# Router logits with the gate held and the activations moving, in an attention and expert kernel

**Profiler page.** One profiled execution on the slowest core, in us unless ns is written; L12 is line 12 of the kernel. 1 busy time (PEld: TensorE's weight loads), 2 busy tenths in 40 slices (PEclk: granted clock), 3 DMA queues, 4 the chain that ended last, 5 costly groups with the idle time before them and its releaser, 6 DMA issues. The chain is left out here.

```text
span 2210.5 us, 57976 instructions
## 1 busy us (share of the span) xinstructions
PE 2088.9 (94%) x16512; PEld 2009.9 (91%) x16512; DVE 1865.3 (84%) x6129; ACT 1676.9 (76%) x4795; POOL 1401.8 (63%) x2094
## 2 busy tenths in 40 slices
PE   7999999999999999999999999999899998888984
PEld 6999999999999998999999998999799898888884
DVE  7999999999999999999999999999864446666687
ACT  6989888888888988888898888889655554444531
POOL 4555655565555555888778877876656646666656
PEclk9999999999999999999999999999899999999997
DMA  7777777777777766876666666666688878888897
GB/s 206 184 185 190 184 178 189 178 182 187 184 186 185 182 173 164 223 188 173 174 180 175 176 166 163 176 175 167 217 265 271 272 240 277 280 277 277 264 323 240
DMA packets 262128, 457.32 MB, mean 207 GB/s; under 512 B 36544, under 2 KB 148672, under 8 KB 261824
## 3 DMA queue, kind: packets, MB, share of 16 engines
q1 hardware_dynamic: 237248, 386.48, 63.3%
q0 software_dynamic: 24576, 67.14, 9.6%
HBM read 141.00 MB, written 144.70 MB: 129 GB/s over the span
## 5 line engine op out<-in xcount | busy, mean ns | idle before, releaser
L792 POOL TENSOR_SCALAR E<-E,rinv 128x256 f32<-128x256 f32 x1024 | 479.6, 479 | 469.4 <-DVE rinv L1105 464.7
L980 ACT ACTIVATE E<-E,negmax 128x256 f32<-128x256 f32 x1024 | 509.0, 502 | 6.4 <-DVE negmax L1130 6.4
L1130 DVE CUSTOM_DVE_ANT_0 E<-pS,m_in 128x256 f32<-128x256 f32 x1024 | 387.4, 416 | 33.9 <-PE pS L889 29.9
L1149 DVE TENSOR_TENSOR PT_lo<-pT,PT_hi 128x512 fp32r<-128x512 f32 x512 | 350.6, 685 | 28.2 <-ACT PT_hi L998 24.2
L1602 POOL DMA_INDIRECT block<-expert_rows,slot x256 | 248.6, 971 | 168.8 <-remote 61.1
L998 ACT ACTIVATE PT_hi<-pT 128x512 fp32r<-128x512 f32 x512 | 304.9, 596 | 9.9 <-PE pT L899 0.7
L899 PE MATMUL pT<-ident,E 128*128 128x128 f32 x2048 | 307.0, 272 | 0.5 <-POOL E L792 0.5
L912 PE MATMUL pV<-PT_hi,V 128*128 128x256 f32 x1024 | 287.6, 303 | 6.4 <-DVE PT_lo L1149 6.4
L964 ACT ACTIVATE qk_sp<-pj 128x256 fp32r<-128x256 f32 x512 | 196.4, 384 | 110.1 <-PE pj L87 95.1
L888 PE MATMUL pS<-qk_st 128*128 128x256 f32 x1024 | 269.2, 284 | 8.9 <-DMA qk_st<-qk_sp 8.7
L889 PE MATMUL pS<-qk_st,qk_sp 128*128 128x256 f32 x1024 | 266.4, 282 | 0.0
(11 more groups left out here) (265 smaller groups left out, 6886.7 us busy)
## 6 DMA issues: line engine op xcount, KB each, us to landing
qk_st<-qk_sp SPq DMA_DIRECT2D x512, 192.0 KB
qk_st<-qk_sp SPq DMA_DIRECT2D x512, 128.0 KB
sorted_rows<-qk_st SPq DMA_DIRECT2D x152, 256.0 KB, 3.5
xg<-sorted_rows SPq DMA_DIRECT2D x76, 512.0 KB
expert_rows<-block SPq DMA_DIRECT2D x76, 512.0 KB
acc<-x_plus_attention SPq DMA_DIRECT2D x35, 256.0 KB
x_in<-in_x SPq DMA_DIRECT2D x32, 256.0 KB
c_in<-in_ctxT SPq DMA_DIRECT2D x32, 256.0 KB
```

What stands on the lines that cost most here:

```text
L792: last = pool.tensor_scalar(e[:, t, :], e[:, t, :], rinv[:, r, t:t + 1], 1.0, ALU.mult, ALU.mult)
L980: last = act.activation(E[r][:, t, :], E[r][:, t, :], ACT.Exp, bias=negmax[:, r, t:t + 1], scale=-1.0, accum_out=rowsum[:, r, t:t + 1])
L1130: last = dve.tensor_tensor_reduce(out=E[r][:, t, :], in0=pS[g % 2][:, t, :], in1=m_in.tile(b)[:, t, :], scale=-1.0, scalar=BIG, op0=ALU.ad ...
L1149: dve.tensor_tensor(lo[:, :, :], pT[n % 2][:, :, :], f32(hi[:, :, :]), ALU.subtract).then_inc(s_ptlo, 1)
```

**Starting point.**

- median of 3 runs: 2210.7 us (2207.07 to 2214.01)
- profiled execution: 2212.34 us, span 2210.5 us
- PE busy: 2088.9 us, 94%
- DVE busy: 1865.3 us, 84%
- ACT busy: 1676.9 us, 76%
- 150 to 700 us: PE, DVE, ACT busy: 546.70, 515.54, 489.69 us of 550
- 700 to 1250 us: PE, DVE, ACT busy: 542.89, 516.02, 480.93 us of 550
- 1600 to 2210 us: PE, DVE, ACT busy: 532.55, 383.28, 289.65 us of 610

**Reference program.**

```python
x = x + xattn(layernorm(x), ctx, ctx, mask, Wq, Wk, Wv, Wo, 16)
xt = layernorm(x).reshape(-1, 256)
scores = sigmoid(xt @ gate_w.T)               # gate_w: 16 x 256
_, idx = top_k(scores + gate_b, 4)
w = take(scores, idx); w = 2.5 * w / sum(w)
y = sum over the chosen e of w_e * (silu(xt @ w1_e.T) * (xt @ w3_e.T)) @ w2_e.T
y = y + shared_expert(xt)
return x + y
```

**Patch.** The logits of a batch were eight products, with 128 tokens of `xrT` as the stationary operand and the 32 columns of the gate's two parts moving, and VectorE added the two parts straight from PSUM. Now the gate is held, its 32 columns four times side by side (128 columns), and 256 tokens of `xrT` move through it: four products, with the logits lying across the partitions. VectorE copies for each of the two tiles of tokens the 32 partitions that belong to it into `lgT`, which is the buffer of `rowcol`; after two batches one transpose (`lt`) turns the four tiles back, and one reduction adds their parts. The logits move from step 7 to step 5, the transpose stands at step 7 of every second batch. Two small scratch buffers of the router now share the place of others.

```diff
@@ -186,8 +186,8 @@
         self.pos = sb("pos", [P, most + 1, N_EXPERTS])
         self.over, self.need = sb("over", [P, N_EXPERTS]), sb("need", [P, N_EXPERTS])
         self.scan = [sb(f"scan{n}", [P, N_EXPERTS]) for n in range(2)]
-        self.before = sb("before", [P, N_EXPERTS])
-        self.done, self.passed = sb("done", [P, N_EXPERTS]), sb("passed", [P, 1])
+        self.before = self.scan[0]
+        self.done, self.passed = self.over, sb("passed", [P, 1])
         self.s_exp, self.s_mask = sem("exp"), sem("mask")
         self.s_weight, self.s_ended, self.s_slot = sem("weight"), sem("ended"), sem("slot")
         self.s_chain = sem("chain")
...
@@ -387,10 +387,10 @@
 
     WO_STEPS = (14, H, H + 6, H + 8)
 
-    BN2_STEPS, AG2_STEP, XN2_STEP, XN_OUT_STEP, RT_STEP, LG_STEP = (10, 11), 12, 13, 0, 2, 7
+    BN2_STEPS, AG2_STEP, XN2_STEP, XN_OUT_STEP, RT_STEP, LG_STEP, LT_STEP = (10, 11), 12, 13, 0, 2, 5, 7
 
     router = shared.router
-    SET_FROM = [(SET_BATCHES * s + SET_BATCHES + 1) * H + LG_STEP + 1 for s in range(SETS - 1)]
+    SET_FROM = [(SET_BATCHES * s + SET_BATCHES + 1) * H + LT_STEP + 1 for s in range(SETS - 1)]
     RANK_STEP = 10
     RANKS_AT = [(GROUP_START[g + 1] + 2) * H + RANK_STEP for g in range(EARLY_GROUPS)]
     SCATTER_STEPS = 1.5
...
@@ -494,8 +494,12 @@
         xn2 = shared.rows.tiles[:2]
         xrT = pair_of("xrT", [P, NK, S])
         sv = Ring(sb, sem, "sv", 2, [P, NT, D], F32)
-        gate = sb("gate_parts", [P, NK, 2 * N_EXPERTS], F32R)
+        COPIES = P // (2 * N_EXPERTS)
+        gate = sb("gate_parts", [P, NK, COPIES, 2 * N_EXPERTS], F32R)
+
         rowcol = sb("rowcol", [P, P])
+        lgT = rowcol
+        assert COPIES == SET_TILES
         st62, mv2 = sb("st62", [P, NT, 6]), sb("mv2", [P, NT, 2])
         veps2, rstd2 = sb("veps2", [P, NT]), sb("rstd2", [P, NT])
         s_bn2, s_agg2, s_veps2, s_rstd2, s_xn2 = (sem(n) for n in ("s_bn2", "s_agg2", "s_veps2", "s_rstd2", "s_xn2"))
...
@@ -545,8 +549,11 @@
                 use(g, ("xT", b + 1))
             if h == RT_STEP and 0 <= b - 2 < EARLY:
                 use(g, ("rT", b - 2))
-            if h == LG_STEP and 0 <= b - 2 < EARLY:
+            ends = b - 2 == EARLY - 1
+            if 0 <= b - 2 < EARLY and h == LG_STEP:
                 use(g, ("lg", b - 2))
+            if 0 <= b - 2 < EARLY and h == LT_STEP and ((b - 2) % SET_BATCHES == SET_BATCHES - 1 or ends):
+                use(g, ("lt", (b - 2) // SET_BATCHES))
             for c in range(EARLY_GROUPS):
                 if g == RANKS_AT[c]:
                     use(g, ("rk", c))
...
@@ -831,12 +838,13 @@
                     if n == 0:
                         pe.wait_ge(s_gatelo, 1)
                     pe.wait_ge(s_pjfree, number[("rT", n)] + 1)
-                    for t in range(NT):
-                        for k in range(NK):
-                            for part in range(2):
-                                last = pe.matmul(ps[:, t * 2 * N_EXPERTS:(t + 1) * 2 * N_EXPERTS],
-                                                 xrT[part][:, k, t * P:(t + 1) * P], gate[:, k, :],
-                                                 start=k + part == 0, stop=k == NK - 1 and part == 1)
+                    for k in range(NK):
+                        for part in range(2):
+                            last = pe.matmul(ps[:, 0:S], gate[:, k, :, :].rearrange("p c n -> p (c n)"), xrT[part][:, k, :],
+                                             start=k + part == 0, stop=k == NK - 1 and part == 1)
+                elif kind == "lt":
+                    pe.wait_ge(s_pjfree, number[("lg", min((n + 1) * SET_BATCHES, EARLY) - 1)] + 1)
+                    last = pe.transpose(ps[:, 0:P], lgT[:, :], ident[:, :])
                 elif kind == "rk":
                     last = router.ranks(pe, n, ps)
                 elif kind == "v":
...
@@ -939,7 +947,7 @@
 
             def hi_part(what):
                 kind, n = what[0], what[1]
-                if kind in ("wo", "lg", "rk"):
+                if kind in ("wo", "lg", "lt", "rk"):
                     return
                 act.wait_ge(s_pj, number[what] + 1)
                 ps = pj[number[what] % 2]
...
@@ -1007,7 +1015,8 @@
                     act.activation(att[0][:, j, :], att_sum[pair % 2][:, :], ACT.Copy).then_inc(s_atthi, 1)
                 if g == H:
                     act.wait_ge(shared.s_gate, 3 * DMA)
-                    act.activation(gate[:, :, 0:N_EXPERTS], shared.gate[:, :, :], ACT.Copy).then_inc(s_gatehi, 1)
+                    act.activation(gate[:, :, :, 0:N_EXPERTS], shared.gate[:, :, :].unsqueeze(2).broadcast_to([P, NK, COPIES, N_EXPERTS]),
+                                   ACT.Copy).then_inc(s_gatehi, 1)
                 if g == SHARED_STEP:
                     act.wait_ge(s_pj, number[("v", B - 1, 2 * NT - 1)] + 1)
                     act.wait_ge(shared.s_sw, 2 * DMA)
...
@@ -1016,7 +1025,7 @@
                     act.activation(shared.sw2[0], c_in.tiles[1][:, 0, :], ACT.Copy).then_inc(shared.s_swhi, 1)
                 if g in SET_FROM:
                     t = SET_FROM.index(g)
-                    act.wait_ge(s_pjfree, number[("lg", SET_BATCHES * (t + 1) - 1)] + 1)
+                    act.wait_ge(s_pjfree, number[("lt", t)] + 1)
                     router.exponentials(act, t)
             act.activation(shared.warm[:, :], shared.gate_b[:, 0:1], ACT.Silu)
 
...
@@ -1060,10 +1069,19 @@
                 ps = pj[number[what] % 2]
                 if kind == "lg":
                     dve.wait_ge(s_pj, number[what] + 1)
-                    logits, at = n // SET_BATCHES, n % SET_BATCHES * NT
-                    scores = dve.reduce_sum(router.sc[logits % 2][:, at:at + NT, :],
-                                            ps[:, 0:NT * 2 * N_EXPERTS].rearrange("p (t i e) -> p t e i", t=NT, i=2), AXX)
-                    scores.then_inc(s_pjfree, 1)
+                    turn, at = divmod(n, SET_BATCHES)
+                    if at == 0 and turn:
+                        dve.wait_ge(s_pj, number[("lt", turn - 1)] + 1)
+                    for t in range(NT):
+                        mine = slice((at * NT + t) * 2 * N_EXPERTS, (at * NT + t + 1) * 2 * N_EXPERTS)
+                        last = dve.tensor_copy(lgT[mine, :], ps[mine, t * P:(t + 1) * P])
+                    last.then_inc(s_pjfree, 1)
+                    return
+                if kind == "lt":
+                    dve.wait_ge(s_pj, number[what] + 1)
+                    tiles = min(SET_BATCHES, EARLY - n * SET_BATCHES) * NT
+                    dve.reduce_sum(router.sc[n % 2][:, 0:tiles, :],
+                                   ps[:, 0:tiles * 2 * N_EXPERTS].rearrange("p (t i e) -> p t e i", t=tiles, i=2), AXX).then_inc(s_pjfree, 1)
                     return
                 if kind == "rk":
                     dve.wait_ge(s_pj, number[what] + 1)
...
@@ -1165,8 +1183,11 @@
                         aggregate2(b - 1)
                 if g == H:
                     dve.wait_ge(s_gatehi, 1)
-                    dve.tensor_tensor(gate[:, :, N_EXPERTS:2 * N_EXPERTS], shared.gate[:, :, :], f32(gate[:, :, 0:N_EXPERTS]),
-                                      ALU.subtract).then_inc(s_gatelo, 1)
+                    for k in range(NK):
+                        last = dve.tensor_tensor(gate[:, k, :, N_EXPERTS:2 * N_EXPERTS],
+                                                 shared.gate[:, k, :].unsqueeze(1).broadcast_to([P, COPIES, N_EXPERTS]),
+                                                 f32(gate[:, k, :, 0:N_EXPERTS]), ALU.subtract)
+                    last.then_inc(s_gatelo, 1)
                     dve.wait_ge(s_iota, 2)
                     dve.tensor_scalar(shared.tri[:, :], rowcol[:, :], 0.0, None, ALU.is_gt).then_inc(shared.s_tri, 1)
                 if g == SHARED_STEP + 1:

```

**Predicted.** TensorE was taken to set the pace in attention, VectorE close behind. Stalls at step 5, net of the products' saving, summed to 11 us more, of which 9 were taken: 2219 us, range 2202 to 2231.

**After the run.** Slower: a run takes 1.3% more time than it did.

| | before | after |
|---|---|---|
| median of 6 runs each | 2211.6 us (2207.1 to 2214.0) | 2240.8 us (2236.8 to 2245.3) |
| profiled execution: time, span | 2212.3, 2210.5 us | 2245.9, 2243.9 us |
| PE busy | 2088.9 us | 2087.7 us |
| DVE busy | 1865.3 us | 1876.8 us |
| 700 to 1250 us: PE busy of 550 | 542.89 us | 529.17 us |

The ratio is 1.0133, with a 95% interval of 1.0118 to 1.0148. All of it lies in attention: from the last scores product to the end both traces show 658 us.

The account below looks back on a forecast made before the run.

Parts of the forecast that it names:

- What TensorE saves: Attention's logits products: four of 0.48 us replace eight of 0.89; 0.41 us in 31 batches, less 16 transposes: 11 us.
- The stall at step 5: Value projection, now third, waits for VectorE's eviction of the query or key part: 1.9 us even batches, 0.4 odd.
- Why VectorE is late there: Step 5, even batches: the chooser's large product delays VectorE's eviction, which starts at 701.33 and ends at about 701.7.
- What is lost by step 8: Buffers followed to step 8: about 0.7 us net lost per even batch, 16 costing 11 us; odd batches' gain eaten.
- gaps elsewhere: Outside the steps counted: gaps absorb part of the 11 us loss, so 9 was taken.
- The rival of the prediction: VectorE's step-5 lag shorter in most batches, or caught up: TensorE's 11 us come through, 2202 us; faster by over 0.3%: 0.18.

**Why the prediction had the direction right and the size wrong.**

The prediction was 2219 us with a range of 2202 to 2231; the kernel took 2240.8.

**Main cause.** The loss comes from the place of the logits among the uses of the two alternating PSUM banks, not from the new form. With logits at step 5 the value projection of that step is two uses behind the query part of the same step and has to wait until VectorE has evicted it. The old eight products moved to step 5, with nothing of the new form, took 2247.4 us against 2210.2 (ratio 1.0166); the changed kernel had 1.0133; the new form left at step 7, with the transpose at step 8 and the chooser one step later, had 0.9978. In the traces step 5 is 52.3 us longer over all batches, some 38 of them waiting. A second cost followed, at steps 10 to 12: 11.9 of the 32.7 us between the two traces.

**What TensorE saves: right.** The prediction gave back 0.41 us of TensorE in each of 31 batches, less 0.1 us for each of 16 transposes, 11 us. The traces of before and after have 10.9 us over 30 batches (step 7 shorter by 25.3 us, the products at step 5 14.4).

**The stall at step 5: right.** It had the value projection, now in third place, wait for the eviction of the query part, 1.9 us in even batches and 0.4 in odd ones. In most batches step 5 grew by 2.47 and 0.94 us, which without the 0.48 of the products is 1.99 and 0.46.

**Why VectorE is late there: half right.** It named the chooser's large product. That it delays the eviction is so; its own work is only about half of the reason, and GpSimd the other. With the chooser one step later the product took 0.42 us instead of 1.13, and the mask's addition, which came to its place, 0.90 us instead of 0.17, both times until GpSimd was through with splitting the context. Product and reduction took 1.55 us in place of the 0.84 that they take alone, and the even batches wait 1.53 us longer than the odd ones. Moving the chooser brought only 0.2% (ratio 1.0114 instead of 1.0133, with intervals that overlap), as steps 10 to 12 took back 6 of the 10 us won at step 5. The Trainium skill, SBUF — State Buffer, section "Who interferes with whom", says that a VectorE instruction with two SBUF inputs contends with a GpSimd instruction that reads SBUF, over a pair of ports that is locked exclusively. Both traces agree: product and mask each have two inputs in SBUF, as has GpSimd's split, and they end 0.29 and 0.04 us behind it, sooner than their whole time alone (0.42 and 0.17) would have it.

**What is lost by step 8: mis-sized.** The prediction followed the stall on to step 8, less the wait that goes and the logits that leave step 7, and had a net loss of 0.7 us in an even batch and none in an odd one, 11 us in all. A typical even batch lost 2.47 - 0.57 - 0.90 = 1.0 us from step 5 to 7, a typical odd one 0.2, and four batches 2.5 to 2.8, in which step 6 was longer as well; why was not followed up. Steps 5 to 7 come to 52.3 - 3.1 - 25.3 = 23.9 us, about double: some 18 in the even batches and 6 in the odd ones.

**The term that was not in the sum: the crowding of DMAs.** The DMAs around steps 7 to 9 (stacking, clearing, storing, loading) crowd (in one batch 5.76 us lie between the stacking ahead of a load and the one behind it, in place of 6.35), and the stacked operands for the scores land late: 11.9 us at steps 10 to 12. The likely reason is that step 7 is 0.8 to 0.9 us shorter; no run changed that alone. With the clears left out behind steps 7 and 9 and made later instead, that became -1.9 us and the kernel took 2226.5 us (ratio 1.0078 instead of 1.0133). The prediction supposed that gaps elsewhere would absorb a part and went down from 11 to 9; the neighbourhood added instead. 23.9 + 11.9 less 3.1 in the other steps is the 32.7 us between the two traces; the medians differ by 29.

**The rival of the prediction.** It held that VectorE's lag would be shorter in most batches, or that VectorE would catch up, and TensorE's gain come through. Neither came: with a stall of this size the evictions of the projection are late as well (VectorE idle 1.30 us for them), and the time is lost for all engines.

**What the gain is worth without the stall.** Logits at step 3, a step without a value projection, left the changed kernel at 2215.2 us (ratio 1.0026), since the key part of step 4 then waited some 0.3 us for the eviction of step 3, and the crowding at steps 10 to 12 still cost 7.7 us. At step 7 the new form was 0.2% faster than the kernel before, though TensorE was busy 0.4% less than in the kernel before with the chooser alone moved as well (2068.7 us in place of 2077.6; that one took 2199.0 us, the new form 2196.2). Why steps 8 to 10 take back 10 us there was not separated; the two transposed steps, VectorE's two copies of 285 ns and the DMAs all stand near.

**What to carry to other kernels.**

Where several kinds of work share two alternating buffers, inserting one use changes which eviction the uses behind it wait for: number the uses on both sides of the insertion, and read from the trace when the eviction two uses back ends, before counting what the moved work costs. A step that gets shorter may also move DMAs together (here the likely reading, not shown by itself), so look at what is issued there and who waits for the last of it. When an engine is late at one place, see what its neighbour on GpSimd does at that moment before blaming the size of the operation.

**What the runs showed of the hardware that was not expected.**

- A VectorE addition of 128x64 bf16 elements took 0.90 us (alone 0.17) while GpSimd subtracted two SBUF operands, and a product of 128x256 took 1.13 us (alone 0.42); both ended with GpSimd's operation or up to 0.29 us behind it.
- A DMA issue of SyncE, 0.60 us as a rule, took 1.44 and 1.36 us where stacking, clearing, storing and loading followed close on each other. What held the issue is not shown.
- VectorE's copy of 32 partitions x 128 elements out of PSUM took 285 ns, more than the reduction of 128 partitions x 64 elements (215 ns) that stood there before: a copy of half the elements in all was not shorter. In one partition it had 128 elements, the reduction 64.
